# The bias of an edge layer taken from TensorE to ScalarE, in a graph layer on one core

### Which function is being tuned?

```python
def edge_nn(x, W, b):
    h = relu(x @ W.T + b)
    return relu(h @ W.T + b)

h = maximum(layernorm(x), 0)                  # x: 50000 x 256
S = h[src]                                    # 50000 edges
for r in range(2):
    msgs = where(rel == r, edge_nn(S, W_rel[r], b_rel[r]), msgs)
agg = segment_sum(msgs, dst, 50000)
gates = agg @ W_ih.T + b_ih + b_hh            # 50000 x 1024
i, f, g, o = split(gates, 4)
hn = sigmoid(o) * tanh(sigmoid(i) * tanh(g))
z = relu(hn @ W1.T + b1)
z = relu(z @ W2.T + b2)
out = x + z @ W3.T + b3
```

### What does the change do?

In the joint part, layer h no longer adds its bias by a matmul (one per half, two per pair). ScalarE adds it as it reads the bank: two instructions of 256 columns write the 32-bit value `h_f`, two more write the 16-bit high half, each with a bias column that is picked from a table by the pair's number. VectorE makes the low half from `h_f` and the high half, both in SBUF, and TensorE may write the bank again once the high half is made. The table of biases is made once, ahead of the loop. In all steps the marking of repeated targets, two instructions on two columns with a semaphore between them, becomes two independent instructions on one column each, and one wait in `hidden` is dropped.

```diff
-SPARE = 65536.0
+SPARE = 61440.0
+assert SPARE >= NODES + 2 * P and 0 == SPARE % 32
...
             def high_h(k):
                 if k.within(PAIRS):
                     act.wait_ge(h_done, k.n + 1)
-                    nc.scalar.activation(h_hi[:, k.slot(2), :], B_H[k.bank][:, :], ACT.Relu).then_inc(h_hi_ready, 1)
+                    if k.both:
+                        if k.is_(NB):
+                            act.wait_ge(pair_bias_ready, 1)
+
+                        act.wait_ge(h_ready, k.n)
+                        for m in range(KH):
+                            half = slice(m * PAIR, (m + 1) * PAIR)
+                            last = nc.scalar.activation(h_f[:, half], B_H[k.bank][:, half], ACT.Relu,
+                                                        bias=pair_bias[:, bass.ds(k.n * KH + m, 1)])
+                        for m in range(KH):
+                            half = slice(m * PAIR, (m + 1) * PAIR)
+                            last = nc.scalar.activation(h_hi[:, k.slot(2), half], B_H[k.bank][:, half], ACT.Relu,
+                                                        bias=pair_bias[:, bass.ds(k.n * KH + m, 1)])
+                        last.then_inc(h_hi_ready, 1)
+                    else:
+                        nc.scalar.activation(h_hi[:, k.slot(2), :], B_H[k.bank][:, :], ACT.Relu).then_inc(h_hi_ready, 1)
...
-                    nc.vector.memset(earlier[:, same_span(t).start:same_span(t).stop - 1, :], 1.0)
-                nc.vector.tensor_scalar(earlier[:, same_span(t).stop - 1, :], iotaf[:, :], part_id[:, 0:1], None, ALU.is_lt)
+                    nc.vector.memset(earlier[:, same_span(t).start:same_span(t).stop - 1, :], SPARE)
+                nc.vector.tensor_scalar(earlier[:, same_span(t).stop - 1, :], iotaf[:, :], part_id[:, 0:1], SPARE, ALU.is_lt, ALU.mult)
...
+            chained(alternate)
+            nc.vector.tensor_scalar(other_rel[:, :], pair_rel[:, :], 0.0, None, ALU.is_equal).then_inc(pair_rel_ready, 1)
+            dve.wait_ge(pair_rel_ready, 1)
+            dve.wait_ge(weights_in, 16 * WEIGHT_LOADS)
+            for m in range(KH):
+                last = nc.vector.tensor_scalar(other_bias[:, :, m], other_rel[:, :], brel_col[:, 0, m:m + 1], None, ALU.mult)
+            chained(last)
+            bias_of = pair_bias[:, :].rearrange("p (n m) -> p n m", m=KH)
+            for m in range(KH):
+                last = nc.vector.scalar_tensor_tensor(out=bias_of[:, :, m], in0=pair_rel[:, :], scalar=brel_col[:, 1, m:m + 1],
+                                                      in1=other_bias[:, :, m], op0=ALU.mult, op1=ALU.add)
+            last.then_inc(pair_bias_ready, 1)
...
             def low_h(k):
                 if k.within(PAIRS):
-                    dve.wait_ge(h_hi_ready, k.n + 1)
-                    nc.vector.scalar_tensor_tensor(out=h_lo[:, k.slot(2), :], in0=B_H[k.bank][:, :], scalar=0.0,
-                                                   in1=h_hi[:, k.slot(2), :], op0=ALU.max,
-                                                   op1=ALU.subtract).then_inc(h_ready, 1)
+                    if k.both:
+                        dve.wait_ge(h_hi_ready, k.n + 1)
+                        nc.vector.tensor_tensor(h_lo[:, k.slot(2), :], h_f[:, :], h_hi[:, k.slot(2), :],
+                                                ALU.subtract).then_inc(h_ready, 1)
+                    else:
+                        dve.wait_ge(h_hi_ready, k.n + 1)
+                        nc.vector.scalar_tensor_tensor(out=h_lo[:, k.slot(2), :], in0=B_H[k.bank][:, :], scalar=0.0,
+                                                       in1=h_hi[:, k.slot(2), :], op0=ALU.max,
+                                                       op1=ALU.subtract).then_inc(h_ready, 1)
...
-            def marked(k):
+            def rows_to(k):
                 if k.within(PAIRS):
                     dve.wait_ge(before_ready, k.n + 1)
-                    nc.vector.scalar_tensor_tensor(out=idx_f[:, k.slot(4), :], in0=before[:, k.slot(4), :], scalar=SPARE,
-                                                   in1=dst_slot[:, bass.ds(k.n * 2, 2)], op0=ALU.mult,
-                                                   op1=ALU.add).then_inc(idx_f_ready, 1)
-
-            def rows_to(k):
-                if k.within(PAIRS):
-                    dve.wait_ge(idx_f_ready, k.n + 1)
 
                     wait_from(dve, scattered, (k.n - 7) * 32)
-                    nc.vector.tensor_tensor(scatter_idx[:, k.slot(8), :], idx_f[:, k.slot(4), :], spare_row[:, :],
-                                            ALU.min).then_inc(idx_ready, 1)
+                    for t in range(2):
+                        last = nc.vector.tensor_scalar(scatter_idx[:, k.slot(8), t:t + 1], before[:, k.slot(4), t:t + 1],
+                                                       dst_slot[:, bass.ds(k.n * 2 + t, 1)], spare_row[:, t:t + 1],
+                                                       ALU.add, ALU.min)
+                    last.then_inc(idx_ready, 1)
...
-                    dve.wait_ge(gate_ready, k.n * CHUNKS + half * 3 + 3)
...
-                wait_from(pe, h_ready, k.n if k.both else k.n - 1)
+                if k.is_(NB):
+                    pe.wait_ge(h_ready, k.n)
+                elif k.both:
+                    pe.wait_ge(h_hi_ready, k.n)
+                else:
+                    wait_from(pe, h_ready, k.n - 1)
                 for m in range(KH):
                     ps = B_H[k.bank][:, m * PAIR:(m + 1) * PAIR]
-                    nc.tensor.matmul(ps, brel_parts[:, bass.ds(r * D + m * P, P)], ones16[:, :], start=True, stop=False)
+                    if not k.both:
+                        nc.tensor.matmul(ps, brel_parts[:, bass.ds(r * D + m * P, P)], ones16[:, :], start=True, stop=False)
                     todo = []
                     for kk in range(KH):
                         w = [relT[:, bass.ds(r * REL_W + (kk * 2 + s) * D + m * P, P)] for s in range(2)]
                         v = [t[:, k.slot(2), kk * PAIR:(kk + 1) * PAIR] for t in (s_hi, s_lo)]
                         todo += products((w, v))
                     for i, (lhs, rhs) in enumerate(todo):
-                        last = nc.tensor.matmul(ps, lhs, rhs, start=False, stop=i == len(todo) - 1)
+                        last = nc.tensor.matmul(ps, lhs, rhs, start=k.both and i == 0, stop=i == len(todo) - 1)
```

More of the change, by code:

```diff
@@ L93 @@
 CHUNKS = 6
-WEIGHT_LOADS = 14
+WEIGHT_LOADS = 15
 CHUNK_ROWS = [0, 512, 768, 128, 640, 896]
@@ L218, in build @@
         spare_row = sb("spare_row", [P, 2])
-        pair_start = sb("pair_start", [1, PAIRS])
+        pair_start = sb("pair_start", [P, PAIRS])
         iota_tile = sb("iota_tile", [P, TILES])
@@ L228, in build @@
         dst_slot = sb("dst_slot", [P, TILES])
-        pair_rel = sb("pair_rel", [1, PAIRS], I32)
+        pair_rel = sb("pair_rel", [P, PAIRS], I32)
+        pair_bias = sb("pair_bias", [P, PAIRS * KH])
         unit_row = sb("unit_row", [1, UNITS], I32)
@@ L243, in build @@
         gate_b = sb("gate_b", [P, 8])
+        brel_col = sb("brel_col", [P, NUM_REL, KH])
         b1_col = sb("b1_col", [P, 1])
@@ L295, in build @@
         quarter_row = tmp("quarter_row", [1, QUARTERS])
-        flips = tmp("flips", [1, 2, PAIRS])
+        flips = tmp("flips", [P, 2, PAIRS])
+        other_rel = tmp("other_rel", [P, PAIRS])
+        other_bias = tmp("other_bias", [P, PAIRS, KH])
         slot = tmp("slot", [ROWS, COLS])
@@ L361, in build @@
         s_lo = sb("s_lo", [P, 2, KH * PAIR], F16)
+        h_f = sb("h_f", [P, KH * PAIR])
         h_hi = sb("h_hi", [P, 2, KH * PAIR], F16)
@@ L370, in build @@
         before = sb("before", [P, 4, 2])
-        idx_f = sb("idx_f", [P, 4, 2])
         scatter_idx = sb("scatter_idx", [P, 8, 2], I32)
@@ L404, in build @@
         pair_rel_ready = sem("pair_rel_ready")
+        pair_bias_ready = sem("pair_bias_ready")
         unit_row_ready = sem("unit_row_ready")
@@ L441, in build @@
         before_ready = sem("before_ready")
-        idx_f_ready = sem("idx_f_ready")
         idx_ready = sem("idx_ready")
@@ L693, in _ @@
             act.dma_start(brel_row[:, :], b_rel.rearrange("r d -> (r d)").partition_broadcast(2)).then_inc(weights_in, 16)
+            act.dma_start(brel_col[:, :, :], b_rel.rearrange("r (c p) -> p r c", p=P)).then_inc(weights_in, 16)
             act.dma_start(bih_col[:, :], b_ih.rearrange("(c p) -> p c", p=P)).then_inc(weights_in, 16)
@@ L1039, in _ @@
             tiles(COL_GROUPS - 1)
-            alternate = nc.vector.tensor_scalar(flips[:, 0, :], pair_start[:, :], base_s[0:1, QUARTERS - 1, 0:1], None, ALU.is_ge)
+            alternate = nc.vector.tensor_scalar(flips[:, 0, :], pair_start[:, :], base_s[:, QUARTERS - 1, 0:1], None, ALU.is_ge)
             for n, o in enumerate(range(QUARTERS - 2, -1, -1)):
@@ L1046, in _ @@
                 alternate = nc.vector.scalar_tensor_tensor(out=out_t, in0=pair_start[:, :],
```

(6 more changed lines are left out.)

### What did one profiled run look like?

The page is one execution under the profiler, slowest core; times in us unless marked ns, Lnnn a source line. Parts: engine busy times, 40 slices in busy tenths (PEclk is TensorE's granted clock), DMA queues, the critical chain, the costliest instruction groups (busy, mean ns, idle before and its releaser), DMA issues.

```text
span 2243.8 us, 51876 instructions
## 1 busy us (share of the span) xinstructions
PE 2076.3 (93%) x14224; PEld 1397.8 (62%) x14225; DVE 1759.5 (78%) x4311; ACT 1641.5 (73%) x3373; POOL 1182.5 (53%) x917
## 2 busy tenths in 40 slices
PE   5868777768999999999999999999999999999996
PEld 4746555556666666666666666666666666445553
DVE  8657555556888888888888888888888887888886
ACT  3847555557888888888888888888888887666663
POOL 0057777777766666665666666666666644100000
PEclk7669999889999999999999999999999999999998
DMA  9975555558798988898998888898999988998886
GB/s 385 423 244 101 96 99 96 98 95 152 148 181 178 179 166 179 170 180 177 182 182 171 179 173 176 171 176 176 180 179 175 187 153 158 199 189 188 194 192 147
DMA packets 399455, 396.90 MB, mean 177 GB/s; under 512 B 262586, under 2 KB 342006, under 8 KB 393208
## 3 DMA queue, kind: packets, MB, share of 16 engines
q0 software_dynamic: 91200, 157.34, 41.7%
q1 hardware_dynamic: 305636, 238.11, 41.2%
q10 hardware_dynamic: 2516, 0.14, 0.1%
HBM read 185.88 MB, written 156.97 MB: 153 GB/s over the span
## 4 chain that ended last, share of the span: by engine, by line
PE 77%; issue 7%; DMA 6%; POOL 4%; DVE 3%; ACT 3%; POOLq 0%; DVEq 0%; ACTq 0%; SPq 0%
PE bank L1509 33%; PE bank L1456 9%; PE bank L1475 9%; PE bank L1548 6%; PE bank L1523 6%; PE bank L1492 4%; DMA agg<-summed,scatter_idx 4%; PE bank L1438 3%; PE bank L1532 3%; POOL agg L673 2%; POOL xg L657 2%; PE bank L1449 1%; PE bank L1467 1%; DMA a_lo<-row_lo 1%; PE bank L1347 1%
## 5 line engine op out<-in xcount | busy, mean ns | idle before, releaser
L673 POOL DMA_INDIRECT agg<-summed,scatter_idx x400 | 656.4, 1641 | 505.7 <-ACT summed L745 285.2
L1509 PE MATMUL bank<-a_hi,ihT 128*128 128x512 f16 x2400 | 713.8, 379 | 1.7 <-DMA a_lo<-row_lo 1.2
L657 POOL DMA_INDIRECT xg<-in_x,src_ring x384 | 414.2, 1079 | 120.8 <-issue 119.9
L1509 PE MATMUL bank<-a_lo,ihT 128*128 128x512 f16 x1200 | 454.8, 379 | 0.0
L1509 PEld LDWEIGHTS bank<-a_hi,ihT 128*128 128x128 f16 x2400 | 234.4, 98 | 211.9 <-issue 1.4
L1475 PE MATMUL bank<-relT,h_hi 128*128 x1600 | 326.2, 278 | 0.0
L1456 PE MATMUL bank<-s_hi,relT 128*128 128x256 f16 x1600 | 299.8, 282 | 0.0
L681 POOL DMA_DIRECT2D y<-in_x x100 | 133.2, 1332 | 297.7 <-DVE y L1231 287.3
L1456 PE MATMUL bank<-s_lo,relT 128*128 128x256 f16 x800 | 226.2, 283 | 0.0
L1099 DVE SCALAR_TENSOR_TENSOR s_lo<-bank,s_hi 128x512 f16<-128x512 f32 x200 | 136.6, 683 | 111.9 <-ACT s_hi L751 111.9
L1106 DVE SCALAR_TENSOR_TENSOR h_lo<-bank,h_hi 128x512 f16<-128x512 f32 x200 | 137.5, 687 | 110.5 <-ACT h_hi L772 110.5
(11 more groups left out here) (200 smaller groups left out, 4619.6 us busy)
## 6 DMA issues: line engine op xcount, KB each, us to landing
agg_in<-agg SPq DMA_DIRECT2D x100, 512.0 KB, 7.8
y<-in_x POOLq DMA_DIRECT2D x100, 512.0 KB, 9.2
out<-y SPq DMA_DIRECT2D x100, 512.0 KB
agg<-zeros SPq DMA_DIRECT2D x24, 2112.0 KB, 16.0
dst_ring<-dst_rows SPq DMA_DIRECT2D x200, 128.0 KB
agg<-summed,scatter_idx POOLq DMA_INDIRECT x400
xg<-in_x,src_ring POOLq DMA_INDIRECT x384, 5.1
src_ring<-src_slot SPq DMA_DIRECT2D x192, 1.0 KB
```

The source lines that it names most:

```text
L657: nc.gpsimd.indirect_dma_start(out=xg[:, k.slot(8), t, :], out_offset=None, in_=x[:, :], in_offset=bass.IndirectOffsetOnAxis(ap=rows[:, t: ...
L673: nc.gpsimd.indirect_dma_start(out=agg[:, :], out_offset=bass.IndirectOffsetOnAxis(ap=scatter_idx[:, k.slot(8), t:t + 1], axis=0), in_=sum ...
L1509: last = nc.tensor.matmul(N_C[c % 2][:, 0:UNIT], lhs, rhs, start=i == 0, stop=i == len(todo) - 1)
```

### What were the times without the change?

| | |
|---|---|
| time, median of 3 | 2246.85 us (2246.82 to 2250.77) |
| profiled execution | 2245.49 us, span 2243.8 us |
| busy in the span: TensorE (matmuls), VectorE, ScalarE, GpSimd | 93%, 78%, 73%, 53% |
| chain that ended last: share of TensorE | 77% |
| granted TensorE clock from 560 us to 2060 us | 1.00 |
| joint step, mean of 33 steps (from 663.82 to 982.91 us) | 9.67 us |
| layer h's high half (L772), 128x512, in the joint part | 581 ns each |
| layer h's low half (L1106), 128x512 from PSUM, there | 686 ns each |
| a low half from a 32-bit SBUF tile (L1206), 128x512, there | 682 ns each |

### What was predicted before the run?

The prediction took TensorE to bound the joint part: 2247 us, less 32 us for the bias matmuls, plus 4 us for ScalarE's hold-ups and the bias table, gives 2219 us. Range 2211 to 2240 us, chance of faster 0.82.

### Did it help?

New time over old: 0.9868, so faster.

The changed kernel takes 2217.6 us (median; 2214.59 to 2221.19), against 2247.2 us for the kernel before, measured beside it: ratio 0.9868, 95% interval 0.9856 to 0.988, so about 30 us or 1.3% less.

A forecast was written before the change was run, and what follows sets the result against it.

The forecast's parts named there:

- TensorE bounds the joint part: Joint part: TensorE is busy in all of 200 us, so a matmul taken from a joint step shortens it.
- 0.11 us per matmul: TensorE's stream in layer h: the bias matmul starts 0.11 us before the next, so a pair is worth 0.22 us.
- all 146 joint pairs: Joint part: 0.22 us saved on TensorE for each of 146 pairs, 32 us in all.
- a half-width instruction at 0.36 us: ScalarE reading half a bank with a bias: 0.235 + 0.12 = 0.36 us; four make 1.42 us in place of 0.47.
- 95% was forecast: ScalarE in the joint part becomes about 95% busy and holds up TensorE now and then after table loads.
- 0.95 was forecast: ScalarE gains 0.95 us of work per joint step, which still fits in its idle 1.68 us less 0.22.
- The way to the other side: ScalarE, joint step: no overlap, 0.59 us each, 9.88 us per step, about 2278 us; chance of slower 0.11.
- the 3 us that it allowed for stops: Joint steps with table loads: ScalarE holding up TensorE now and then costs 3 us.
- if ScalarE just filled its step: ScalarE, joint step: at 0.49 us per half-width instruction it just fills the step and most of the gain goes.
- for which 1 us was allowed: Before the loop: making the table of biases adds perhaps 1 us.
- 4 us of costs: Added to the forecast time: 3 us for ScalarE holding up TensorE, perhaps 1 us for the table of biases.

### Why was the prediction right?

**The main cause.** The prediction said that TensorE bounds the joint part, so that a matmul taken from it shortens the step. That is what happened: the 30 us come from the two bias matmuls that TensorE no longer does for each pair there. With two matmuls on a tile of zeros put back, and everything else of the change kept, the kernel took 2247.35 us, the time of the kernel before (2247.67 us beside it); with only the bias moved to ScalarE, and VectorE's loop as it was, it took 2218.59 us. The forecast was 2219 us, and the changed kernel took 2217.6 us.

**What a matmul is worth.** The prediction counted 0.11 us per matmul, the distance between starts, and not the 0.273 us that each matmul's row shows as its duration. In the joint part TensorE was busy without a break at the full granted clock (1.00, the 2.4 GHz level), and the step shrank by 0.218 us, two times 0.109. The Trainium skill ("TensorE: Matmul & The Clock Gate", section "Wait — 56ns, not 53.3ns?") gives columns over 2.4 GHz plus 2.5 ns from start to start once warm, an estimate of 109.2 ns for 256 columns; the trace agrees.

**How many pairs.** The prediction multiplied 0.22 us by all 146 joint pairs, 32 us, which was a little too much. Five of the pairs go through layer h before the node part's first chunk, where TensorE is not yet the bound: from 490 to 533 us in the kernel before it was busy for 27.9 of 42.5 us, and its longest waits, 14.1 us together, were for VectorE's low half of layer m. 141 steps bring the gain: 141 x 0.218 = 30.7 us, and the stretch from the first to the last of these steps became 30.7 us shorter (1357.37 to 1326.64 us).

**What ScalarE pays.** The prediction put a half-width instruction at 0.36 us from start to start, half of the 0.47 us of a full-width read without a bias column plus the 0.12 us that a bias column adds to such a read. Measured, four took 1.42 us, 0.355 each. ScalarE's busy share in the joint part went from 83% to 93%, where 95% was forecast; per step that is 0.82 us more, where 0.95 was forecast. The Trainium skill ("ScalarE: Activation LUTs", section "What ACT_TABLE_LOAD costs") gives 280 ns + 0.833 ns per column with a bias column, less 93 ns back to back: an estimate of 400 ns for 256 columns. The trace shows 355 ns, so the measurement decides; the instruction's own 476 to 492 ns are near the 493 ns that the same section of the Trainium skill makes of 256 columns (an estimate by its formula).

**The way to the other side** was that the four half-width instructions would not overlap and would make ScalarE the bound, at 2278 us. They overlap: each lasts 476 or 492 ns and the next starts after 355 ns. How near the edge is was measured: two more of them per pair cost 18 us (2235.74 us), because the gate that follows a table load came late and TensorE's stream lost 0.44 us in every fourth step. In the changed kernel that gate ends at 1431.94 us and the chunk that needs it starts at 1432.12 us, without a wait, and from 560 to 1860 us TensorE's waits add up to 0.4 us. The prediction named the right place, the steps with table loads, but the 3 us that it allowed for stops there were not needed. It also said that most of the gain would go if ScalarE just filled its step. By its own busy sum (7.99 + 4 x 0.49 - 0.47 = 9.48 us, against 9.67 before) most would have stayed; yet with ScalarE at 98% of the step, in the run with two more instructions, 18 of the 30 us went, by those late gates, which a sum of busy time does not show. There is less than two such instructions of room left; whether one fits was not measured.

**What did not matter.** VectorE's shortened loop: alone it took 2247.36 us (ratio 1.0005, 0.9991 to 1.0019). The table of biases, for which 1 us was allowed: VectorE makes it in a wait of 20 us.

**What was luck.** The mechanism was right, but that the total came within 1.4 us is in part luck. The gain was put 1.3 us too high, and 4 us of costs were allowed for that the traces do not show, so the two errors partly cancel. What is left is smaller than the scatter of the runs (2214.59 to 2221.19 us). Much of that scatter can come from the part ahead of the node work: it ended between 531.99 and 541.06 us in the six profiled executions, one per kernel, without an order that follows the changes.

### What carries over to other kernels?

Where one engine's stream has no gaps, an instruction taken from it is worth its distance between starts, times the steps in which that engine is the bound; count only those steps. Before giving work to a second engine, add up what it will be busy for, by distances again, and look at the steps in which it falls behind (here those after a table load): there it holds up the first engine before its mean share reaches 100%. When runs scatter by several us, compare the length of the changed stretch between two marks in the trace: it agreed within 0.4 us among the three kernels with the same matmuls in a step (1357.24 to 1357.60 us), whose spans differed by 8.5 us.

### What did the runs show of the hardware that was not expected?

Two independent one-column VectorE instructions with two column operands last 263 ns each, more than the two dependent two-column instructions that they replace (158 and 151 ns): over 83 steps 25.6 us of busy time became 37.0 us. Fewer dependences did not make the kernel faster (2247.36 us with this change alone, 2247.67 before).

In the changed kernel the DMA engines are busy for 94% of the window from 1300 to 1500 us, 89% before, at nearly the same rate (182 and 179 GB/s), and TensorE did not wait for them there. The scatter's instructions on GpSimd lasted 1679 ns in the mean over the kernel, 1641 before. Why the busy share rose at nearly the same rate was not tested. A busy share of 94% was not a limit here.
